# A mixture-of-experts stage: VectorE's routing step of a couple of units moved across the end of the loop body, ahead of the last scaling

## What was changed

In the loop, the four operations of `route` for the next couple no longer stand behind `scale(n, 1)`. The route of the couple after that one now stands at the end of the body of a couple, between `keep_centred` and `scale(n, STEPS)`. Ahead of the loop both couples are routed instead of the first alone. No operation on data is added or taken out within the loop.

```diff
@@ -1490,8 +1490,7 @@
                 for part in range(5):
                     choose(c, part)
                 keep_centred(c + 2, c % 2)
-                if c == 0:
-                    route(c)
+                route(c)
             scale(0, 0, 0, 1)
             with dve.Fori(0, PAIRS) as i:
                 for j in range(COUPLES):
@@ -1499,8 +1498,6 @@
                     n = i * NCK + 2 * j
                     for g in range(1, STEPS):
                         scale(n, g, j % 2, i * 2 + (j // 2 + 1))
-                        if g == 1:
-                            route(c + 1)
                         if g == 3:
                             spread(c + 1, (j + 1) % 2, i * 2 + ((j + 1) // 2 + 1))
                         if g == 4:
@@ -1516,6 +1513,7 @@
                             choose(c + 2, 4)
                     finish(n + 1, 2 * j + 1, i * COUPLES + (j + 1))
                     keep_centred(c + 4, j % 2)
+                    route(c + 2)
                     scale(n, STEPS, (j + 1) % 2, i * 2 + ((j + 1) // 2 + 1))
```

## The program it belongs to

```python
def _moe(tokens, router_w, w1, b1, w2, b2):        # 16 x 2352 tokens of width 64, 8 experts
    logits = tokens @ router_w.T
    probs = softmax(logits)
    rw, re = top_k(probs, 2)
    rw = rw / maximum(rw.sum(-1, keepdims=True), 1e-12)
    combine = zeros((N, E)).at[arange(N)[:, None], re].set(rw)
    out = tokens
    for e in range(E):
        h = gelu(tokens @ w1[e] + b1[e])
        y = h @ w2[e] + b2[e]
        out = out + combine[:, e:e + 1] * y
    return out
```

## The kernel as it stood

| | before |
|---|---|
| median of three runs | 1975.06 us (1969.08 to 1978.19) |
| profiled execution: time, span | 1975.06 us, 1973.3 us |
| TensorE busy over the span | 1497.0 us (76%) |
| VectorE busy over the span | 1447.9 us (73%) |
| ScalarE busy over the span | 1340.6 us (68%) |
| expert stage, 1480 to 1960 us: TensorE busy | 447.87 of 480.00 us |
| expert stage, 1480 to 1960 us: VectorE busy | 351.96 of 480.00 us |
| expert stage, 1480 to 1960 us: ScalarE busy | 306.80 of 480.00 us |

### One profiled run, no edit

The page is one execution under the profiler, slowest core; times in us unless marked ns, Lnnn a source line. Parts: engine busy times, 40 slices in busy tenths (PEclk is TensorE's granted clock), DMA queues, the critical chain, the costliest instruction groups (busy, mean ns, idle before and its releaser), DMA issues. The chain is left out here.

```text
span 1973.3 us, 29246 instructions
## 1 busy us (share of the span) xinstructions
PE 1497.0 (76%) x7477; PEld 562.6 (29%) x7477; DVE 1447.9 (73%) x2231; ACT 1340.6 (68%) x1742; POOL 997.4 (51%) x696
## 2 busy tenths in 40 slices
PE   6777436777777777777766777776589999999998
PEld 3333211222222222222222222222233444434443
DVE  2344207998898988888888989888266777777677
ACT  3566537778876877787787778767255766676666
POOL 2222136778767877877786678678221211121111
PEclk8888757999888988888888889888778988898889
DMA  4222049999999999999999999999446655655566
GB/s 137 87 72 81 33 107 211 237 247 252 234 251 240 253 236 248 240 244 241 240 251 236 251 237 249 235 243 243 108 159 203 198 175 178 202 198 181 172 201 193
DMA packets 132446, 394.87 MB, mean 200 GB/s; under 512 B 18656, under 2 KB 48928, under 8 KB 132128
## 3 DMA queue, kind: packets, MB, share of 16 engines
q10 hardware_dynamic: 37440, 209.28, 44.9%
q1 hardware_dynamic: 94944, 184.99, 32.3%
HBM read 329.19 MB, written 44.47 MB: 189 GB/s over the span
## 5 line engine op out<-in xcount | busy, mean ns | idle before, releaser
L718 POOL TENSOR_TENSOR cps<-dap,bcs 128x785 f32<-128x785 f32 x256 | 474.7, 1859 | 233.8 <-ACT dap L897 221.2
L814 PE MATMUL ps<-chs,wsb 128*64 128x512 f32 (+1 forms) x1024 | 454.2, 572 | 75.8 <-ACT yall L962 74.1
L1067 DVE TENSOR_TENSOR_SCAN ps<-dap,ps 128x786 f32<-128x786 f32 x256 | 458.8, 1792 | 57.8 <-ACT dap L894 57.6
L820 PE MATMUL ps<-cps,wdel 128*64 128x512 f32 (+1 forms) x1040 | 459.8, 571 | 2.7 <-ACT yall L962 2.7
L894 ACT ACTIVATE dap<-dts,aneg 128x786 f32<-128x786 f32 x257 | 242.8, 945 | 123.2 <-DMA dts<-dts_d 103.9
L1047 DVE TENSOR_TENSOR ps<-ps,bcs 128x786 f32<-128x786 f32 x257 | 247.6, 964 | 87.0 <-PE ps L751 85.9
L1360 ACT ACTIVATE hid<-ps,wsb 128x588 f32<-128x588 f32 x257 | 186.1, 750 | 180.7 <-PE ps L1286 180.3
L751 PE MATMUL ps<-stack,selbc 96*128 96x512 bf16 (+1 forms) x516 | 141.7, 358 | 208.0 <-DVE chs L1082 198.6
L897 ACT ACTIVATE dap<-dts,aneg 128x786 f32<-128x786 f32 x257 | 241.0, 938 | 52.0 <-POOL cps L718 52.0
L1200 POOL TENSOR_TENSOR xn<-cene,rse 128x294 f32<-128x294 f32 x68 | 50.0, 757 | 447.1 <-ACT rse L1349 447.1
L1082 DVE TENSOR_TENSOR chs<-ps,bcs 128x785 f32<-128x785 f32 x256 | 247.1, 965 | 0.0
(11 more groups left out here) (172 smaller groups left out, 2298.5 us busy)
## 6 DMA issues: line engine op xcount, KB each, us to landing
dts<-dts_d ACTq DMA_DIRECT2D x260, 786.0 KB, 11.1
cb<-comb_d SPq DMA_DIRECT2D x264, 294.0 KB, 5.2
stack<-parts SPq DMA_DIRECT2D x204, 98.2 KB, 10.6
dts_d<-dtsb SPq DMA_DIRECT2D x17, 786.0 KB, 11.0
hx<-h_d SPq DMA_DIRECT2D x72, 147.0 KB, 3.9
h_d<-osb SPq DMA_DIRECT2D x102, 98.0 KB, 14.6
xin<-x_dram SPq DMA_DIRECT2D x16, 588.0 KB, 5.3
out_dram<-oute SPq DMA_DIRECT2D x64, 147.0 KB, 5.3
```

What stands on the lines that cost most here:

```text
L718: tt(cp[t % 8][:, :], dap[k][:, 1, 0:TC], bcs[par][:, d, 1, 0:TC], ALU.mult)\
L814: return nc.tensor.matmul(ps[0:64, BY + a, 0:size], lhs, ch[t % 2][:, at:at + size], start=(t % NJ == 0), stop=(t % NJ == NJ - 1))
L820: return nc.tensor.matmul(ps[64:128, BY + a, 0:size], wdel[t // QJ % 2][:, 64 * j:64 * j + 64], cp[t % 8][:, at:at + size], start=(j == 0) ...
L1067: nc.vector.tensor_tensor_scan(x, dap[k][:, 0, :], x, 0.0, ALU.mult, ALU.add)\
```

## On the chip

Change in run time: +1.4%.

| | before | after |
|---|---|---|
| median (four runs of each) | 1975.38 us (1969.08 to 1978.19) | 2006.02 us (2002.77 to 2009.14) |
| ratio, 95% interval | | 1.0144 (1.0097 to 1.0192) |
| profiled execution: time, span | 1975.06 us, 1973.3 us | 1995.16 us, 1993.4 us |

The kernel is slower by 1.44%, 28 us (19 to 38). Thirteen executions of the changed kernel are on record, from 1987.76 to 2013.11 us. TensorE's mean granted clock was 0.878 to 0.883 in the four fastest of them and 0.871 to 0.875 in the four slowest.

What follows compares the result with a forecast made beforehand. The prediction took TensorE to pace the expert stage's couples, its one wait ended by VectorE's scaling; 32 couples x 1.09 us = 35 us, plus at most about 1 us ahead of the loop, gave 2010 us, range 2001 to 2023 us.

Steps and rivals of the forecast that it cites:

- it is the place and not the move across the end of the loop body: Expert stage, couple's start: the route put ahead of the scaling delays it, and with it TensorE, by 1.09 us per couple.
- ScalarE's exponentials are ready: Route's new place: its exponentials are ready by then, as ScalarE had already reached the next table load at 1739.29.
- 1.09 us per couple: Couple's start: the route takes from 1743.67 to the next scaling at 1744.76, delaying TensorE by that much.
- nothing comes back later in the couple: Behind the first scalings: TensorE found inputs ready there already, so moving the route away regains nothing; third scaling's start stays.
- the loop's turn is shifted, not changed, and costs its 1.09 us as well: Loop's turn: keeps its long idle time with the falling clock, merely shifted; counted among the 32 couples at 1.09 us.
- The sum: Expert stage: 32 couples x 1.09 us = 35 us; the extra route ahead of the loop adds at most about 1 us.
- The way to a time that is not slower: Loop's turn: avoiding part of the low-clock stretch, some 4 us a turn, gives back 32 us over 8 turns; about 1977 us.
- waits of 1.4 us leave the clock at 2.4 GHz: Couples away from the turn: 1.4 us idle should not lower the clock; otherwise the time would be far above the range.

## Afterwards

### Why the forecast of a slower kernel held, and which step of it missed

**The main cause.** The change puts the route's four small operations on VectorE between `keep_centred` and the scaling that TensorE's first `second` of a couple waits for. In the kernel before, VectorE was already late there: that scaling started 0.04 us behind `keep_centred`, its gelu had been ready for at least 0.34 us, and TensorE waited 0.34 us for it. After the change the scaling starts 1.08 us behind `keep_centred` and TensorE waits 1.39 us. Of the couples away from the loop's turn, each takes 15.48 us instead of 14.47 us. In the profiled executions 24 of them add 23.6 us, while the seven couples at the turn became 6.9 us shorter together and the span grew by 20.1 us; the medians differ by 28 us (19 to 38). With the move made in those 24 couples alone the kernel took 1.32% longer (0.75% to 1.90%). With the route left in its old place and a useless multiplication of 1.09 us put ahead of the scaling, it took 1.77% longer (1.23% to 2.30%), with 15.46 us per couple. So it is VectorE's time at that place, not what the route computes, reads or waits for.

**That it is the place and not the move across the end of the loop body.** The prediction took this for granted, and it held. With the route as early as in the change, but in the 0.95 us in which VectorE waits for TensorE's last product of the couple, the kernel took 1975.67 us, a ratio of 1.0018 (0.9989 to 1.0048).

**That ScalarE's exponentials are ready.** Right: the four operations ran back to back, and the useless multiplication, which reads nothing of ScalarE, cost an inner couple as much.

**1.09 us per couple.** Nearly right: 1.01 us usual. The 1.09 us had been read from the start of the route to the start of the next scaling in its old place, where the route began 0.09 us before the recorded end of the scaling ahead of it; in the new place 1.04 us passed from its start to the scaling's.

**That nothing comes back later in the couple.** Right. In the usual couple away from the turn, TensorE shows no idle time between its first wait and that of the next couple, before or after. Taking the route away from between the second and third scaling frees VectorE at a point where TensorE never waited for it. That the slack there is finite is shown by the route put directly behind the scaling: TensorE then waited 0.39 us for the next one and the kernel took 0.77% longer.

**That the loop's turn is shifted, not changed, and costs its 1.09 us as well.** This step missed in its mechanism; its size is not settled. The sum had put 1.09 us on each of the eight couples outside those 24, 8.7 us. At the turn VectorE stands still ahead of its next scaling, 3.56 us in the mean of seven turns before and 2.85 us after, and TensorE's second wait fell from 2.91 to 2.21 us. Only part of this comes from the route put ahead of the standstill. With the move at the turn alone the standstill was 3.30 us, and with the move everywhere but at the turn 3.11 us. From the end of `keep_centred` to the scaling behind the standstill, the route at the turn adds 0.78 us against the kernel before (5.14 against 4.36 us) and 0.77 us with the inner couples moved as well (4.69 against 3.92 us), where 1.04 us passes elsewhere. So the standstill takes in 0.26 us of the route. The other 0.45 us of its loss comes with the move in the inner couples, and why is open. By the times, the move at the turn alone cost 0.35% (0.12% to 0.58%), 7 us (2 to 11), which leaves room for the 8.7 us of the sum.

**The way to a time that is not slower: a shorter stretch at the low clock at the turn.** It came in part. In the trace of the changed kernel the stretch at 1.2 GHz was under 4 us at three of the seven turns, where before it was some 10 or 14 us at every one. Those three couples took 19.2 to 19.6 us and the four others 22.87 us in the mean, against 22.34 us before, and this is why the couples of the turn took 6.9 us less in that trace. With the move at the turn alone the stretch was as short at two turns, and the couples of the turn took 22.43 us in the mean. One trace of each kernel does not show how often this happens. The profiled execution lies 11 us below the median. Over the thirteen executions on record the fast ones had the higher mean granted clock (0.878 to 0.883 in the four fastest, 0.871 to 0.875 in the four slowest), so the stretches at the low clock are the likely reason; the turns of the other executions were not traced. The sum had 35 us and the medians differ by 28 us. Some 2 us of that distance are the 1.01 us per inner couple in place of 1.09 us. The rest lies at the turn and in the clock, and how it is shared between them is open.

**Why VectorE stands still at the turn.** No run tests it, but the traces point to the loading of instructions. At all seven turns, before, after, and with the move in either part alone, a packet of 8192 bytes on the DMA queue that the profile names "instruction" began with VectorE already idle, 2.09 to 2.35 us ahead of its restart (before: at 1773.39 us, with the restart at 1775.57 us). Which engine's instructions it held is not recorded.

**That waits of 1.4 us leave the clock at 2.4 GHz.** Right in the trace of the changed kernel: in all its inner couples the granted clock stayed at 1.00. It is not safe, though. With the useless multiplication four of 24 inner couples ran behind their wait of 1.34 us for some microseconds at 1.2 GHz and took 1.6 us longer; with the move in inner couples alone one did. The same trace has waits of the same length in the couples that kept the clock. The Trainium skill, "TensorE: Matmul & The Clock Gate", section "Part 1: The HAM clock gate", says that the moment at which the clock rises after sustained work has begun differs from run to run of the same kernel. Whether the falls seen here differ so between executions is not shown, as one trace of each kernel was kept; within one trace the same instructions took 15.46 or 17.1 us.

### What to carry to other kernels

The price of work moved on an engine depends on who waits for the engine's next result. Find the one wait of the pacing engine in a period, see whose chain ends it, and add nothing to that chain, however idle the engine is on average (VectorE was busy for 73% of this stage). If the work has to be done earlier, put it in front of an operation that waits for the pacing engine anyway: here the same four operations cost 1.0 us per couple behind `keep_centred`, and ahead of `finish` 0.15 us in the mean of the inner couples, with no difference in the kernel's time clear of the noise. Treat the turn of a hardware loop as a place of its own, and count couples by kind before multiplying a cost by their number.

### What was new about the hardware

- At the turn of the loop VectorE issued nothing for 3.20 to 3.93 us in the kernel before, though the gelu it needed was ready; TensorE ran out of inputs behind it, and its clock fell to 1.2 GHz at all seven turns, for some 14 us at the one shown. In each of these standstills a packet of the "instruction" DMA queue began some 2.2 us ahead of the restart.
- That standstill took in only a quarter of the work put ahead of it: 0.26 us of 1.04 us, in two pairs of kernels.
- The same wait of TensorE, 1.34 us in a couple of 15.5 us, was followed by the full clock in 20 inner couples and by the lower level in four of the same run.
